# Attention over a short context: the values product with tokens on partitions, its row sums as four more columns

## The chip, the cores and the metric

The kernel runs on one core of one Trainium2 chip. The metric is the device time of the core in microseconds, the median of several runs. Its engines are TensorE (PE in the profile, its weight loads PEld), VectorE (DVE), ScalarE (ACT), GpSimd (POOL) and SyncE (SP). Each runs its own program in order, and they meet at semaphores.

## What is computed

One layer of cross-attention with 16 heads of 8 features over a context of 32 rows, then a mixture of experts: a shared one and eight routed ones, of which each token uses two, with every expert computed for every token. There are 4 batches of 512 tokens with 128 features, all in float32. Cut to what matters here:

```python
x = x + xattn(layernorm(x), ctx, ctx, mask, Wq, bq, Wk, bk, Wv, bv, Wo, bo)
x = x + ffn(layernorm(x), router_w, router_b, w_up, w_down, shared_w_up, shared_w_down)

# xattn
scores = einsum('bhqd,bhkd->bhqk', qh, kh) / sqrt(128) + mask * -1e9
attn = softmax(scores, axis=-1)             # over 32 context rows
out = einsum('bhqk,bhkd->bhqd', attn, vh)   # heads of 8 features
return out.reshape(B, S, D) @ Wo + bo
```

## The kernel before

All constants, inputs and weights are loaded once into on-chip memory. The work goes in **slots**. The experts set the beat: in each even slot from 12 on, TensorE makes the two *up* products of an expert (`up`, three fp32r passes of 512 columns each, L544, L545 and L548, into `hid`), ScalarE puts silu on them (L311), and in the odd slot three later TensorE makes its *down* product (L582: 8 f32 products, 16 passes, tokens on partitions, into `y`); VectorE adds it, weighed, to `x2` in the slot after (L517, for the first expert of a batch L509). There are 9 experts a batch, thus 18 slots, and 36 in all.

The attention of a batch is spread over the slots of the experts of the batch before. Four tables by hand, `FIRST`, `SECOND`, `THIRD` and `LATER` (L63 to L78), say in which slot, counted from the batch's `BEGINS`, each stage of batch 0, 1, 2 and 3 is issued on its engine; within a slot an engine does the experts' work first and then the stages of each batch in the order in which `attention` lists them. Batch 0 and a large part of batch 1 have no experts beside them. The stages, for a batch of 512 tokens in 4 tiles (`j`) of 128:

- `stats`, `rstd`, `apply`: the layernorm (VectorE, GpSimd). `xt`, `xcopy`: its transpose (TensorE) and copy (ScalarE). `q`, `qhi`, `qlo`: the query product and its split into two fp32r parts.
- `score`: per tile one bank with 16 heads x 32 context rows; the keys are laid out in blocks (`kblk`), so that all heads are in one product of three passes. `evac`: mask added and row maximum (VectorE, L447 and L451). `shift`: maximum subtracted (GpSimd, L272). `exp`: exponential into `prob` (ScalarE, L330).
- `rowsum`, `rsum`: sum over the context and reciprocal (VectorE, L455 and L458). `rspread`: each reciprocal repeated over its head's 8 features (ScalarE, L333). `rturn`, `rcopy`: transposed with 4 passes (TensorE, L639) and copied to `rsumt` (ScalarE, L337).
- `pt`, `ptcopy`: the probabilities of a tile transposed with 4 passes (L632), so that 4 heads x 32 context rows lie on partitions, and copied to `probt` (L341).
- `pv`: the values product (L647). For each group `g` of 4 heads the values in blocks (`vblk`, 128 x 32) are the stationary operand and the transposed probabilities (128 x 512 tokens) move; the result has the features on partitions, 32 of them a group, all in the bank `sc_a`.
- `ot`: that result times `rsumt`, on VectorE (L463). `wo`: the output projection, 4 f32 products with the tokens of `ot` stationary (L652), into `sc_b`. `x2`: the residual sum and the statistics of the second layernorm (L467, L380).
- `rstd2`, `apply2`, `x2t`, `x2hi`, `x2lo`: second layernorm, transposed (L659) and split. `logit`: the router's product, 12 fp32r passes that move 8 columns (L544, L545 and L548 into `turn_b`). `top`, `tanh`, `weigh`: the two chosen experts and their weights.

The scores of batch 2 and 3 use `sc_a` and `sc_b` again and wait for `ot_ready` of the batch before.

Of the kernel before, what the change touches and what calls it, by code (L numbers as in the profile page):

```python
# [15 lines left out]
P = 128  # L16
B, S, D = 4, 512, 128
CTX = 32
# [97 lines left out]
def xattn_moe(nc: bass.Bass, x, mask, keys_in, query_in, value_in, rows_in, w_up_t, w_down_t, pick_const, out):  # L116
    with ExitStack() as stack:
# [32 lines left out]
        vblk = sb("vblk", [P, B, D])  # L150
# [12 lines left out]
        rowsum = sb("rowsum", [P, NT, H])  # L163
        rsum = sb("rsum", [P, NT, H])
        rspread = sb("rspread", [P, NT, H, HD])
        rsumt = sb("rsumt", [D, S])
# [35 lines left out]
        rturn_done = sem("rturn_done")  # L202
# [4 lines left out]
        xnt_copied, qhi_ready, prob_ready, pt_copied, rspread_ready, rsumt_ready = sem("xnt_copied"), sem("qhi_ready"), sem("prob_ready"), sem("pt_copied"), sem("rspread_ready"), sem("rsumt_ready")  # L207
# [4 lines left out]
        stats_ready, xn_ready, qlo_ready, max_ready, rsum_ready = sem("stats_ready"), sem("xn_ready"), sem("qlo_ready"), sem("max_ready"), sem("rsum_ready")  # L212
        score_evac, rowsum_ready, ot_ready = sem("score_evac"), sem("rowsum_ready"), sem("ot_ready")
# [88 lines left out]
        def _(act):  # L302
# [10 lines left out]
            def attention(b, slot):  # L313
# [11 lines left out]
                if hi:  # L325
                    act.wait_ge(shifted_ready, NT * b + hi)
                    if b:
                        act.wait_ge(rowsum_ready, NT * (b - 1) + hi)
                        act.wait_ge(ptr_done, NT * (b - 1) + hi)
                    nc.scalar.activation(prob[:, lo:hi], score[:, lo:hi], ACT.Exp).then_inc(prob_ready, hi - lo)  # L330
                if due(b, slot, "rspread"):
                    act.wait_ge(rsum_ready, b + 1)
                    nc.scalar.activation(rspread[:, :, :, :], rsum[:, :, :].unsqueeze(3).broadcast_to([P, NT, H, HD]),  # L333
                                         ACT.Copy).then_inc(rspread_ready, 1)
                if due(b, slot, "rcopy"):
                    act.wait_ge(rturn_done, b + 1)
                    nc.scalar.activation(rsumt[:, :], sc_b[:, :], ACT.Copy).then_inc(rsumt_ready, 1)  # L337
                for j in range(NT):
                    if due(b, slot, "ptcopy", j):
# [3 lines left out]
                                             ACT.Copy).then_inc(pt_copied, 1)  # L343
                if due(b, slot, "x2hi"):
# [24 lines left out]
        def _(dve):  # L369
# [38 lines left out]
            def setup_values():  # L408
# [6 lines left out]
                nc.vector.tensor_tensor(vblk[:, :, :].rearrange("p b (g j d) -> p (b g) j d", g=NG, j=GH),  # L415
# [8 lines left out]
            def attention(b, slot):  # L424
# [16 lines left out]
                for j in range(NT):  # L441
                    if due(b, slot, "evac", j):
# [3 lines left out]
                        dve.wait_ge(s_done, NT * b + j + 1)  # L446
                        nc.vector.scalar_tensor_tensor(score[:, j], msk[:, b, j].unsqueeze(1).broadcast_to([P, H, CTX]), MASK_SCALE,  # L447
# [4 lines left out]
                lo, hi = tiles_due(b, slot, "rowsum")  # L452
                if hi:
                    dve.wait_ge(prob_ready, NT * b + hi)
                    nc.vector.tensor_reduce(rowsum[:, lo:hi], prob[:, lo:hi], AX_X, ALU.add).then_inc(rowsum_ready, hi - lo)  # L455
                if due(b, slot, "rsum"):
                    dve.wait_ge(rowsum_ready, NT * (b + 1))
                    nc.vector.reciprocal(rsum[:, :, :], rowsum[:, :, :]).then_inc(rsum_ready, 1)  # L458
# [79 lines left out]
        def _(pe):  # L538
# [47 lines left out]
            def attention(b, slot):  # L586
# [14 lines left out]
                for j in range(NT):  # L601
                    if due(b, slot, "score", j):
                        if j == 0:
# [5 lines left out]
                            if b >= 2:  # L609
                                pe.wait_ge(ot_ready, b)  # L610
# [117 lines left out]
```

## Time and profile before

| | us |
|---|---|
| runs shown | 197.72, 197.5, 199.49 (median 197.72) |
| the profiled execution's own time | 197.82 |
| its span, from first to last instruction | 195.7 |
| TensorE busy | 169.4 (87%) |
| TensorE weight loads busy | 144.3 (74%) |
| VectorE busy | 120.3 (61%) |
| ScalarE busy | 81.6 (42%) |
| GpSimd busy | 38.7 (20%) |

A profile shows for each instruction when it began and how long it took, and what released it. The mean of a matmul's duration reaches past the start of the next one, as they are pipelined; the distance between starts, or the chain of waits, tells what one costs in a stream. An f32 product is in the trace as two passes, each with its weight load; fp32r products and transposes are one pass. The granted clock of TensorE is told as a share of 2.4 GHz; 0.50 is 1.2 GHz. In names such as `y<-wdn,silu` the moving operand stands first and the stationary one second.

### The profile page before, as it was taken

What the parts mean: (1) busy time and instruction counts of PE and PEld (TensorE: products, weight loads), DVE (VectorE), ACT (ScalarE), POOL (GpSimd) and SP (SyncE); (2) the same over time, 40 slices, a digit from 0 to 9 for tenths busy, and PEclk for the clock granted to TensorE, in tenths of its full rate; (3) what the DMA queues carried; (4) which work ended last, traced back from release to release, by engine and by line L of the source; (5) the groups of instructions that cost most, each with busy time, mean ns of one, the idle gap of its engine ahead of it and who ended that gap; (6) DMA issues with size and microseconds to landing.
All of it is one profiled execution on the core that took longest, in us unless ns stands there. A gap on an engine that the chain in (4) does not pass through costs nothing.

```text
span 195.7 us, 2986 instructions
## 1 busy us (share of the span) xinstructions
PE 169.4 (87%) x1082; PEld 144.3 (74%) x1082; DVE 120.3 (61%) x386; ACT 81.6 (42%) x131; POOL 38.7 (20%) x46
## 2 busy tenths in 40 slices
PE   1259749375999999999899999998999999999992
PEld 1128517163998888898797978997988998989992
DVE  2869967689246866868484566958335638142433
ACT  3051750118337252329555443278461333343420
POOL 0623600663007122420050022620000200000000
PEclk9999997955699999999999999999999999999999
DMA  5990000000000000000100000001000000100001
GB/s 185 299 374 4 0 0 0 2 3 0 0 0 0 3 2 0 0 5 10 44 3 0 0 0 3 0 0 55 3 0 0 3 0 0 55 3 0 0 0 54
DMA packets 2557, 5.44 MB, mean 28 GB/s; under 512 B 240, under 2 KB 1264, under 8 KB 2288
## 3 DMA queue, kind: packets, MB, share of 16 engines
q1 hardware_dynamic: 2112, 4.87, 6.5%
q10 hardware_dynamic: 432, 0.40, 1.2%
q8 instruction: 8, 0.13, 0.3%
q14 instruction: 5, 0.04, 0.1%
HBM read 4.22 MB, written 1.05 MB: 27 GB/s over the span
## 4 chain that ended last, share of the span: by engine, by line
PE 71%; DVE 13%; ACT 6%; issue 4%; POOL 3%; DMA 2%; DVEq 0%; ACTq 0%; POOLq 0%
PE y L582 29%; PE hid L544 9%; PE hid L548 8%; PE hid L545 8%; PE sc_a L647 2%; DVE xn L388 2%; ACT prob L330 2%; DVE score L447 2%; POOL rstd L261 2%; DMA xin<-in_x 2%; PE turn_b L600 2%; DVE rowmax L451 1%; ACT L311 1%; PE turn_b L632 1%; DVE rowsum L455 1%
## 5 line engine op out<-in xcount | busy, mean ns | idle before, releaser
L582 PEld LDWEIGHTS y<-wdn,silu 128*128 128x128 f32 x576 | 69.9, 193 | 3.1 <-issue 0.8
L582 PE MATMUL y<-wdn,silu 128*128 128x128 f32 x576 | 70.9, 277 | 0.0
L311 ACT ACTIVATE silu<-hid 128x512 f32<-128x512 f32 x72 | 42.3, 599 | 48.8 <-PE hid L548 46.1
L517 DVE SCALAR_TENSOR_TENSOR x<-y,comb,x 128x128 f32<-128x128 f32 x128 | 35.9, 343 | 34.7 <-PE y L582 34.5
L544 PE MATMUL hid<-x2t_hi,wup_hi 128*128 128x512 f32 x72 | 32.9, 456 | 3.9 <-ACT silu L311 3.9
L548 PE MATMUL hid<-x2t_lo,wup_hi 128*128 128x512 f32 x72 | 29.3, 407 | 0.0
L545 PE MATMUL hid<-x2t_hi,wup_lo 128*128 128x512 f32 x72 | 29.1, 405 | 0.0
L272 POOL TENSOR_TENSOR score<-score,rowmax 128x512 f32<-128x512 f32 (+1 forms) x15 | 17.3, 1152 | 37.4 <-DVE rowmax L451 37.4
L544 PEld LDWEIGHTS hid<-x2t_hi,wup_hi 128*128 128x128 f32 x72 | 14.1, 196 | 8.2 <-ACT silu L311 5.0
L260 POOL TENSOR_SCALAR vareps<-mv 128x4 f32<-128x4 f32 x8 | 1.8, 230 | 76.7 <-DVE mv L383 76.7
L548 PEld LDWEIGHTS hid<-x2t_lo,wup_hi 128*128 128x128 f32 x72 | 14.1, 195 | 3.3
L545 PEld LDWEIGHTS hid<-x2t_hi,wup_lo 128*128 128x128 f32 x72 | 14.2, 197 | 2.3 <-issue 0.5
L330 ACT ACTIVATE prob<-score 128x512 f32<-128x512 f32 (+2 forms) x9 | 8.6, 961 | 11.4 <-POOL score L272 11.4
L455 DVE TENSOR_REDUCE rowsum<-prob 128x16 f32<-128x512 f32 (+2 forms) x10 | 10.0, 998 | 2.4 <-ACT prob L330 2.4
L451 DVE TENSOR_REDUCE rowmax<-score 128x16 f32<-128x512 f32 x16 | 11.0, 686 | 0.5
L388 DVE TENSOR_SCALAR xn<-xin,mv,rstd 128x128 f32<-128x128 f32 x16 | 8.9, 616 | 2.2 <-POOL rstd L261 2.2
L261 POOL TENSOR_TENSOR rstd<-vareps,minus_half 128x4 f32<-128x4 f32 x8 | 8.3, 1040 | 0.7
L388 DVE TENSOR_SCALAR xn<-x,mv,rstd 128x128 f32<-128x128 f32 x16 | 4.5, 342 | 4.4 <-POOL rstd L261 4.4
L346 ACT ACTIVATE x2t_hi<-turn_a 128x512 fp32r<-128x512 f32 x4 | 2.4, 599 | 10.4 <-PE turn_a L659 10.4
L463 DVE TENSOR_TENSOR ot<-sc_a,rsumt 128x512 f32<-128x512 f32 x4 | 2.8, 688 | 6.2 <-PE sc_a L647 6.2
L632 PE MATMUL turn_a<-cst,prob 128*128 128x128 f32 x32 | 4.9, 274 | 1.3 <-ACT prob L330 1.3
L509 DVE TENSOR_TENSOR x<-y,x 128x512 f32<-128x512 f32 x4 | 2.7, 686 | 5.2 <-PE y L582 5.2
(107 smaller groups left out, 203.0 us busy)
## 6 DMA issues: line engine op xcount, KB each, us to landing
wup<-in_w_up_t SPq DMA_DIRECT2D x1, 1152.0 KB, 8.4
wdn<-in_w_down_t SPq DMA_DIRECT2D x1, 1152.0 KB, 11.1
xin<-in_x SPq DMA_DIRECT2D x4, 256.0 KB, 8.5
out<-x SPq DMA_DIRECT2D x4, 256.0 KB, 2.0
msk<-in_mask SPq DMA_DIRECT2D x1, 256.0 KB, 8.8
cst<-in_query_in SPq DMA_DIRECT2D x1, 142.5 KB, 3.4
value_s<-in_value_in ACTq DMA_DIRECT2D x1, 132.0 KB, 3.6
rows_s<-in_rows_in ACTq DMA_DIRECT2D x1, 132.0 KB, 6.2
```

The costliest lines, as they stand in the source:

```text
L261: nc.gpsimd.tensor_tensor(rstd[:, which, :], vareps[:, which, :], minus_half[:, :], ALU.pow).then_inc(done, 1)
L272: nc.gpsimd.tensor_tensor(flat, flat, rowmax[:, lo:hi].rearrange("p j h -> p (j h)").unsqueeze(2) .broadcast_to([P, (hi - lo) * H, CTX]), ...
L311: nc.scalar.activation(silu[:, n % RING], hid[n % FC][:, :], ACT.Silu).then_inc(silu_ready, 1)
L330: nc.scalar.activation(prob[:, lo:hi], score[:, lo:hi], ACT.Exp).then_inc(prob_ready, hi - lo)
L388: nc.vector.tensor_scalar(dst[:, j, :], src[:, j, :], mv[:, which, j, 0:1], rstd[:, which, j:j + 1], ALU.subtract, ALU.mult).then_inc(done, 1)
L451: nc.vector.tensor_reduce(rowmax[:, j], score[:, j], AX_X, ALU.max).then_inc(max_ready, 1)
L455: nc.vector.tensor_reduce(rowsum[:, lo:hi], prob[:, lo:hi], AX_X, ALU.add).then_inc(rowsum_ready, hi - lo)
L517: last = nc.vector.scalar_tensor_tensor(x2[:, b, j], y[k % 2][:, j * D:(j + 1) * D], comb[:, b % 2, j, e - 1:e], x2[:, b, j], ALU.mult, AL ...
L544: nc.tensor.matmul(dst, s_hi, m_hi, start=start, stop=False)
L545: nc.tensor.matmul(dst, s_lo, m_hi, start=False, stop=False)
L548: return nc.tensor.matmul(dst, s_hi, m_lo, start=False, stop=stop)
L582: last = nc.tensor.matmul(y[k % 2][:, j * D:(j + 1) * D], silu[:, (FC * k + c) % RING, j * P:(j + 1) * P], weight(wdn, c0 + c), start=(c = ...
```

## The change

The operands of the values product change places. Now the transposed probabilities of one tile and one head group (128 x 128) are stationary, and the values in blocks move. `vblk` has 36 columns for each group: 32 of values, and 4 of constants (one for each head of the group, with ones on the rows of its context), so that columns 32 to 35 of the result are the row sums of the exponentials. The result has tokens on partitions, in 16 products of 36 columns, 8 in `sc_a` and 8 in `sc_b`. VectorE takes the reciprocals of the sums from there (two instructions) and multiplies (two) into `onorm`; TensorE turns `onorm` (stage `oturn`, 4 passes) into `sc_a`, ScalarE copies it to `ot` (`ocopy`), and the projection follows as before, on `ocopied`. The stages `rowsum`, `rsum`, `rspread`, `rturn` and `rcopy` are gone. The tables have new slots for `pt`, `ptcopy`, `pv`, `ot` and partly for `wo`.

```diff
-             shift=[3, 4, 5, 6], exp=[3, 4, 5, 6], rowsum=[5, 6, 7, 7], rsum=7, rspread=7, rturn=8, rcopy=9,
-             pt=[6, 6, 7, 8], ptcopy=[4, 5, 6, 7], pv=8, ot=8, xb=7, wo=9, x2=9, rstd2=9, apply2=9, x2t=10, x2hi=11,
+             shift=[3, 4, 5, 6], exp=[3, 4, 5, 6], pt=[6, 6, 7, 8], ptcopy=[4, 5, 6, 7], pv=8, ot=8, oturn=8, ocopy=8, xb=7, wo=9, x2=9, rstd2=9, apply2=9, x2t=10, x2hi=11,
...
-        vblk = sb("vblk", [P, B, D])
+        vblk = sb("vblk", [P, B, NG, CTX + GH])
...
                 if hi:
                     act.wait_ge(shifted_ready, NT * b + hi)
                     if b:
-                        act.wait_ge(rowsum_ready, NT * (b - 1) + hi)
...
-                if due(b, slot, "rspread"):
-                    act.wait_ge(rsum_ready, b + 1)
-                    nc.scalar.activation(rspread[:, :, :, :], rsum[:, :, :].unsqueeze(3).broadcast_to([P, NT, H, HD]),
-                                         ACT.Copy).then_inc(rspread_ready, 1)
-                if due(b, slot, "rcopy"):
-                    act.wait_ge(rturn_done, b + 1)
-                    nc.scalar.activation(rsumt[:, :], sc_b[:, :], ACT.Copy).then_inc(rsumt_ready, 1)
...
+                if due(b, slot, "ocopy"):
+                    act.wait_ge(oturn_done, b + 1)
+                    nc.scalar.activation(ot[:, :], sc_a[:, :], ACT.Copy).then_inc(ocopied, 1)
...
+                blocks = vblk[:, :, :, :].rearrange("p b g w -> p (b g) w")
+                nc.vector.tensor_copy(blocks[:, :, CTX:], cst[:, C_GROUP:C_IOTA].unsqueeze(1).broadcast_to([P, B * NG, GH]))
...
                         dve.wait_ge(s_done, NT * b + j + 1)
+                        if b:
+                            dve.wait_ge(prob_ready, NT * (b - 1) + j + 1)
...
-                    dve.wait_ge(rsumt_ready, b + 1)
-                    nc.vector.tensor_tensor(ot[:, :], sc_a[:, :], rsumt[:, :], ALU.mult).then_inc(ot_ready, 1)
+                    half = NT * NG // 2
+                    parts = [bank_[:, 0:half * (CTX + GH)].rearrange("p (n w) -> p n w", n=half) for bank_ in (sc_a, sc_b)]
+                    for i, part in enumerate(parts):
+                        last = nc.vector.reciprocal(rsum[:, i * half:(i + 1) * half], part[:, :, CTX:])
+                    own(last)
+                    for i, part in enumerate(parts):
+                        last = nc.vector.tensor_tensor(onorm[:, 2 * i:2 * i + 2].rearrange("p j (g h d) -> p (j g) h d", g=NG, h=GH),
+                                                       part[:, :, 0:CTX].rearrange("p n (h d) -> p n h d", h=GH),
+                                                       rsum[:, i * half:(i + 1) * half].unsqueeze(3).broadcast_to([P, half, GH, HD]),
+                                                       ALU.mult)
+                    last.then_inc(ot_ready, 1)
...
                             if b >= 2:
-                                pe.wait_ge(ot_ready, b)
+                                pe.wait_ge(ocopied, b)
...
-                if due(b, slot, "rturn"):
-
-                    pe.wait_ge(rspread_ready, b + 1)
-                    for j in range(NT):
-                        last = nc.tensor.transpose(sc_b[:, j * P:(j + 1) * P], rspread[:, j].rearrange("p h d -> p (h d)"), ident)
-                    last.then_inc(rturn_done, 1)
...
-                    for g in range(NG):
-                        rows = slice(g * CTX, (g + 1) * CTX)
-                        last = nc.tensor.matmul(sc_a[rows, :], vblk[:, b, rows], probt[:, g, :], start=True, stop=True)
+                    for j in range(NT):
+                        for g in range(NG):
+                            at = (j % 2 * NG + g) * (CTX + GH)
+                            last = nc.tensor.matmul((sc_a, sc_b)[j // 2][:, at:at + CTX + GH], probt[:, g, j * P:(j + 1) * P],
+                                                    vblk[:, b, g], start=True, stop=True)
                     last.then_inc(pv_done, 1)
+                if due(b, slot, "oturn"):
+                    pe.wait_ge(ot_ready, b + 1)
+                    for j in range(NT):
+                        last = nc.tensor.transpose(sc_a[:, j * P:(j + 1) * P], onorm[:, j], ident)
+                    last.then_inc(oturn_done, 1)
                 if due(b, slot, "wo"):
-                    pe.wait_ge(ot_ready, b + 1)
+                    pe.wait_ge(ocopied, b + 1)
```

What this does to the order on TensorE, at three places. A count such as x8 is of products in the program; the lines are those of each version's own code. First, TensorE in batch 0, from the third tile of its transposed probabilities to the first scores of batch 1, before:

```order
L632 MATMUL turn_a<-cst,prob 128x128 x4
L600 MATMUL hid<-xnt,cst 128x512
L632 MATMUL turn_b<-cst,prob 128x128 x4
L639 MATMUL sc_b<-cst,rspread 128x128 x4
L647 MATMUL sc_a<-probt,vblk 32x512 x4
L544 MATMUL hid<-kblk_hi,qt_hi 128x512
L545 MATMUL hid<-kblk_hi,qt_lo 128x512
L548 MATMUL hid<-kblk_lo,qt_hi 128x512
L544 MATMUL hid<-kblk_hi,qt_hi 128x512
```

The same place now:

```order
L628 MATMUL turn_a<-cst,prob 128x128 x4
L596 MATMUL hid<-xnt,cst 128x512
L628 MATMUL turn_b<-cst,prob 128x128 x4
L638 MATMUL sc_a<-vblk,probt 128x36 x8
L638 MATMUL sc_b<-vblk,probt 128x36 x8
L644 MATMUL sc_a<-cst,onorm 128x128 x4
L540 MATMUL hid<-kblk_hi,qt_hi 128x512
L541 MATMUL hid<-kblk_hi,qt_lo 128x512
L544 MATMUL hid<-kblk_lo,qt_hi 128x512
L540 MATMUL hid<-kblk_hi,qt_hi 128x512
```

The transposes of the spread reciprocals (`rspread`) are gone from ahead of the values product; the product itself is 16 products of 36 columns, and the transposes of `onorm`, which wait for VectorE, stand between it and the scores of batch 1.

Second, TensorE at the values product of batch 1, amid the experts of batch 0, before:

```order
L544 MATMUL hid<-x2t_hi,wup_hi 128x512
L545 MATMUL hid<-x2t_hi,wup_lo 128x512
L548 MATMUL hid<-x2t_lo,wup_hi 128x512
L647 MATMUL sc_a<-probt,vblk 32x512 x4
L594 MATMUL turn_a<-cst,xn 128x128 x4
L582 MATMUL y<-wdn,silu 128x128 x8
L652 MATMUL sc_b<-value_s,ot 128x128 x4
L544 MATMUL hid<-x2t_hi,wup_hi 128x512
```

The same place now:

```order
L578 MATMUL y<-wdn,silu 128x128 x8
L638 MATMUL sc_a<-vblk,probt 128x36 x8
L638 MATMUL sc_b<-vblk,probt 128x36 x8
L540 MATMUL hid<-x2t_hi,wup_hi 128x512
L541 MATMUL hid<-x2t_hi,wup_lo 128x512
L544 MATMUL hid<-x2t_lo,wup_hi 128x512
L540 MATMUL hid<-x2t_hi,wup_hi 128x512
L541 MATMUL hid<-x2t_hi,wup_lo 128x512
L544 MATMUL hid<-x2t_lo,wup_hi 128x512
L590 MATMUL turn_a<-cst,xn 128x128 x4
L578 MATMUL y<-wdn,silu 128x128 x8
L644 MATMUL sc_a<-cst,onorm 128x128 x4
```

The product moved behind the down product of its slot; an up pair and a down product stand between it and the transposes of `onorm`, and one more up pair ahead of the projection.

Third, TensorE at the first experts of batch 0, from the second chunk of the first up pair on (the last row before is the first tile of batch 1's probabilities), before:

```order
L544 MATMUL hid<-x2t_hi,wup_hi 128x512
L545 MATMUL hid<-x2t_hi,wup_lo 128x512
L548 MATMUL hid<-x2t_lo,wup_hi 128x512
L544 MATMUL hid<-x2t_hi,wup_hi 128x512
L545 MATMUL hid<-x2t_hi,wup_lo 128x512
L548 MATMUL hid<-x2t_lo,wup_hi 128x512
L544 MATMUL hid<-x2t_hi,wup_hi 128x512
L545 MATMUL hid<-x2t_hi,wup_lo 128x512
L548 MATMUL hid<-x2t_lo,wup_hi 128x512
L582 MATMUL y<-wdn,silu 128x128 x8
L632 MATMUL turn_a<-cst,prob 128x128 x4
```

The same place now:

```order
L540 MATMUL hid<-x2t_hi,wup_hi 128x512
L541 MATMUL hid<-x2t_hi,wup_lo 128x512
L544 MATMUL hid<-x2t_lo,wup_hi 128x512
L628 MATMUL turn_a<-cst,prob 128x128 x4
L540 MATMUL hid<-x2t_hi,wup_hi 128x512
L541 MATMUL hid<-x2t_hi,wup_lo 128x512
L544 MATMUL hid<-x2t_lo,wup_hi 128x512
L540 MATMUL hid<-x2t_hi,wup_hi 128x512
L541 MATMUL hid<-x2t_hi,wup_lo 128x512
L544 MATMUL hid<-x2t_lo,wup_hi 128x512
L578 MATMUL y<-wdn,silu 128x128 x8
```

That tile's four transposes moved from behind the first down product to ahead of the second up pair.

## Rows read from the trace of the kernel before

**Rows 1.** Busy time by stretch, core 0; each engine in the header's order

```profile
core 0: us, PE busy (x) PEld busy (x) DVE busy (x) ACT busy (x) POOL busy (x), PEclk, DMA share, GB/s
25.00:29.00 4.00, 1.45 (x12) 0.58 (x12) 2.61 (x6) 1.95 (x5) 0.00 (x0) 0.94 0.00 0
29.00:34.00 5.00, 5.00 (x22) 3.67 (x19) 3.29 (x6) 0.57 (x1) 0.00 (x0) 0.70 0.00 0
...
44.00:49.00 5.00, 2.81 (x7) 1.70 (x7) 4.83 (x18) 4.00 (x5) 1.60 (x2) 0.50 0.00 0
...
54.00:92.00 38.00, 38.00 (x265) 33.56 (x264) 26.92 (x92) 17.62 (x29) 10.02 (x11) 1.00 0.01 1
...
134.00:160.00 26.00, 26.00 (x188) 23.02 (x187) 13.34 (x44) 12.13 (x22) 1.27 (x2) 1.00 0.03 11
```

**Rows 2.** Chain that ended last: start us, us, what

```profile
53.62 0.44 PE turn_a L632 x4
54.05 0.23 PE hid L544
...
63.52 1.00 PE sc_a L647 x8
...
70.95 0.86 PE turn_b L600 x2
...
146.58 0.99 PE sc_a L647 x8
...
178.99 1.78 PE y L582 x16
```

**Rows 3.** Timeline, router's weight loads: start, us, engine, line, what, count

```profile
40.72 0.33 PEld L545 LDWEIGHTS turn_b<-rt_hi,x2t_lo 128*128 128x128 f32 x1
...
42.85 0.33 PEld L548 LDWEIGHTS turn_b<-rt_lo,x2t_hi 128*128 128x128 f32 x1
...
85.75 0.19 PEld L545 LDWEIGHTS turn_b<-rt_hi,x2t_lo 128*128 128x128 f32 x1
...
86.86 0.19 PEld L548 LDWEIGHTS turn_b<-rt_lo,x2t_hi 128*128 128x128 f32 x1
```

**Rows 4.** Timeline of batch 0 around its values product; same columns

```profile
23.44 1.68 DVE L415 TENSOR_TENSOR vblk<-vrep,cst 128x512 f32<-128x512 f32 x1
...
24.06 0.66 PE L632 MATMUL turn_b<-cst,prob 128*128 128x128 f32 x4
...
24.39 0.68 ACT L323 ACTIVATE qt_hi<-hid,cst 128x512 fp32r<-128x512 f32 x1
...
26.86 0.63 ACT L333 ACTIVATE rspread<-rsum 128x512 f32<-128x512 f32 x1 [1.79 <-DVE rsum L458]
...
27.40 0.58 ACT L341 ACTIVATE probt<-turn_b 128x512 f32<-128x512 f32 x1
...
27.54 0.42 PEld L639 LDWEIGHTS sc_b<-cst,rspread 128*128 128x128 f32 x4 [3.07 <-ACT rspread L333]
...
28.13 1.58 PE L647 MATMUL sc_a<-probt,vblk 128*32 128x512 f32 x8
...
29.65 0.80 PE L544 MATMUL hid<-kblk_hi,qt_hi 128*128 128x512 f32 x1
...
31.33 0.69 DVE L447 SCALAR_TENSOR_TENSOR score<-msk,hid 128x512 f32<-128x512 f32 x1 [0.88 <-PE hid L548]
...
33.97 0.69 DVE L467 TENSOR_TENSOR x<-sc_b,xb 128x512 f32<-128x512 f32 x1
```

**Rows 5.** Groups by line and form: line, engine, operation, shapes, count | busy, mean ns

```profile
L517 DVE SCALAR_TENSOR_TENSOR x<-y,comb,x 128x128 f32<-128x128 f32 x128 | 35.9, 343 | 34.7 <-PE y L582 34.5
...
L463 DVE TENSOR_TENSOR ot<-sc_a,rsumt 128x512 f32<-128x512 f32 x4 | 2.8, 688 | 6.2 <-PE sc_a L647 6.2
...
L458 DVE RECIPROCAL rsum<-rowsum 128x64 f32<-128x64 f32 x4 | 2.2, 550 | 0.1
```

**Rows 6.** Timeline, load of the second up pair, batch 0

```profile
48.23 0.29 PEld L544 LDWEIGHTS hid<-x2t_hi,wup_hi 128*128 128x128 f32 x1 [2.91 <-ACT silu L311]
```

More of the change, by code:

```diff
@@ L162, in xattn_moe @@
         prob = sb("prob", [P, NT, H, CTX])
[L163 to L166, printed above, removed]
+        rsum = sb("rsum", [P, NT * NG, GH])
+        onorm = sb("onorm", [P, NT, D])
         probt = sb("probt", [P, NG, S])
@@ L201, in xattn_moe @@
         xt_done, q_done, s_done, ptr_done, pv_done = sem("xt_done"), sem("q_done"), sem("s_done"), sem("ptr_done"), sem("pv_done")
-        rturn_done = sem("rturn_done")
+        oturn_done, ocopied = sem("oturn_done"), sem("ocopied")
         wo_done, x2t_done, logit_done = sem("wo_done"), sem("x2t_done"), sem("logit_done")
@@ L206, in xattn_moe @@
         ctxrep_ready, upw_hi = sem("ctxrep_ready"), sem("upw_hi")
-        xnt_copied, qhi_ready, prob_ready, pt_copied, rspread_ready, rsumt_ready = sem("xnt_copied"), sem("qhi_ready"), sem("prob_ready"), sem("pt_copied"), sem("rspread_ready"), sem("rsumt_ready")
+        xnt_copied, qhi_ready, prob_ready, pt_copied = sem("xnt_copied"), sem("qhi_ready"), sem("prob_ready"), sem("pt_copied")
         x2hi_ready, tanh_ready, silu_ready = sem("x2hi_ready"), sem("tanh_ready"), sem("silu_ready")
@@ L211, in xattn_moe @@
         kt_ready, kblk0_ready, vblk_ready, const_ready, upw_lo = sem("kt_ready"), sem("kblk0_ready"), sem("vblk_ready"), sem("const_ready"), sem("upw_lo")
-        stats_ready, xn_ready, qlo_ready, max_ready, rsum_ready = sem("stats_ready"), sem("xn_ready"), sem("qlo_ready"), sem("max_ready"), sem("rsum_ready")
-        score_evac, rowsum_ready, ot_ready = sem("score_evac"), sem("rowsum_ready"), sem("ot_ready")
+        stats_ready, xn_ready, qlo_ready, max_ready = sem("stats_ready"), sem("xn_ready"), sem("qlo_ready"), sem("max_ready")
+        score_evac, ot_ready = sem("score_evac"), sem("ot_ready")
         x2_ready, stats2_ready, xn2_ready, x2lo_ready = sem("x2_ready"), sem("stats2_ready"), sem("xn2_ready"), sem("x2lo_ready")
@@ L414, in setup_values @@
                 groups = cst[:, C_GROUP:C_IOTA].unsqueeze(1).unsqueeze(3).broadcast_to([P, B * NG, GH, HD])
-                nc.vector.tensor_tensor(vblk[:, :, :].rearrange("p b (g j d) -> p (b g) j d", g=NG, j=GH),
+                blocks = vblk[:, :, :, :].rearrange("p b g w -> p (b g) w")
+                nc.vector.tensor_copy(blocks[:, :, CTX:], cst[:, C_GROUP:C_IOTA].unsqueeze(1).broadcast_to([P, B * NG, GH]))
+                nc.vector.tensor_tensor(blocks[:, :, 0:CTX].rearrange("p n (j d) -> p n j d", j=GH),
                                         vrep[:, :, :].rearrange("p b (g j d) -> p (b g) j d", g=NG, j=GH),
@@ L451, in attention @@
                         nc.vector.tensor_reduce(rowmax[:, j], score[:, j], AX_X, ALU.max).then_inc(max_ready, 1)
[L452 to L458, printed above, removed]
                 if due(b, slot, "ot"):
                     dve.wait_ge(pv_done, b + 1)
-                    dve.wait_ge(rsumt_ready, b + 1)
-                    nc.vector.tensor_tensor(ot[:, :], sc_a[:, :], rsumt[:, :], ALU.mult).then_inc(ot_ready, 1)
+                    half = NT * NG // 2
[9 more added lines that the diff above has]
+                    last.then_inc(ot_ready, 1)
                 if due(b, slot, "x2"):
```

10 lines of the change are left out of this document (4 added, 6 removed).

## Prediction

> **What bounds the kernel now.** I read the table of stretches first [rows 1]. From 54 to 92 us and from 134 to 160 us TensorE is busy for the whole stretch (38.00 of 38.00, 26.00 of 26.00) at a granted clock of 1.00, that is 2.4 GHz; VectorE is busy for 26.92 and 13.34 of these, ScalarE for 17.62 and 12.13. So from about 50 us on, a microsecond that TensorE gets or is spared is a microsecond of the kernel, and what VectorE and ScalarE are spared is worth nothing. Before 50 us it is otherwise: TensorE waits in a chain through all engines (1.45 us busy of 4.00 in 25:29, 2.81 of 5.00 in 44:49, the latter at clock 0.50, 1.2 GHz). There the order of events counts. The change touches both parts: the values product of batch 0 lies at 28 us in the chain, those of batches 1, 2 and 3 in the full stretches.
>
> The chain of waits gives the prices at full clock [rows 2]. An f32 product runs as two passes, each with its own weight load. Sixteen passes of the down product (128 moving columns) take 1.78 us, 0.111 each. Two passes with 512 columns take 0.86, so 0.43 each: moving costs 0.43/512 = 0.84 ns a column, and 36 columns 31 ns. Four transposes take 0.44. An fp32r pass with 512 columns takes 0.23. The old values product has eight passes of 512 columns and takes 1.00 and 0.99 (first and last of the three in the full part), where eight times 0.43 would be 3.4: its four products write 32 partitions each and run beside each other.
>
> **What the new values product costs.** It has 16 products, so 32 passes, each of which loads 128 columns of probabilities and moves only 36 columns. No row of before has that form; the nearest are the router's passes: 128 columns loaded, 8 moved [rows 3]. In the stretch at full clock the loads of pass 2 and pass 12 start at 85.75 and 86.86: 1.11/10 = 0.111 us a pass, though moving 8 columns is next to nothing. At half clock the same distance is 2.13/10 = 0.213. So a pass with few columns goes at the pace of its load. The down passes, which load and move 128 columns, take the same 0.111, so load and move lie beside each other. Bounds: 0.031 a pass if an f32 load were hidden here and only moving counted; 0.142 if the two added up; I take 0.111, because the router's rows have the same load and less to move. Then 32 x 0.111 = 3.55 us in place of 0.99.
>
> A rule speaks against this change too: the Trainium skill, "TensorE: Matmul & The Clock Gate", Part 3, says that products with few output rows, put on 32-partition slices of the output, run in the array at the same time. The eight old passes in 0.99 us agree with it, and the change gives this up. By its three-tile speed-up of 2.38 on the 3.4 us of serial passes, the old product would cost an estimated 1.4 us and the loss be some 0.4 us smaller a batch; the trace's 0.99 decides.
>
> **The sum, part by part**, with p for the price of a pass.
> - Batches 1 to 3, TensorE: +32p - 0.99 each, so 96p - 2.97; at 0.111 it is +7.68. The four transposes of the spread reciprocals go and four of the normalised result come: 0.44 for 0.44. The output projection keeps its eight passes.
> - Does the longer chain behind the product stall TensorE there? The reciprocals and multiplies are new on VectorE. A reciprocal of 64 values a partition takes 0.550 [rows 5]; for 32 I take 0.275. A multiply of 256 from PSUM lies between 0.343 (128) and 0.688 (512), by the straight line 0.458. Two of each: 1.5 us (bounds 1.0 and 2.5). In the new order an up pair (6 x 0.23 = 1.4) and a down product (1.78) stand between product and transposes, 3.2 us, and again one of the two ahead of the projection, against a ScalarE copy of 0.58 (as at 27.40). Both are covered, even with an expert's sum (four of L517, 35.9/128 = 0.28 each, 1.1 us) ahead of them. Price: nothing; without that cover, up to 1.5 us a batch.
> - VectorE loses the row sums and the old multiply (0.688), ScalarE one copy a batch: nothing in the full stretches. The score evacuations gain a wait on the exponentials of the batch before, long done. Values setup gains a small copy; it has the time of the removed row sums ahead of it.
> - Batch 0, in the chain [rows 4]. Now the product starts at 28.13, since row sums, reciprocal and spread copy (26.86) stand ahead, and the last probability copy runs only at 27.40. Without them that copy follows the query evacuation (ends 24.39 + 0.68 = 25.07) and ends 0.58 later, at 25.65; the last transposes started at 24.06 and the value blocks were ready by 25.12, so neither is later. The product starts 2.5 us earlier, while the clock is still full (0.94 over 25:29). It ends at 25.65 + 32p = 29.2. VectorE's 1.5 us: 30.75. Then the transposes (0.44), behind which the scores of batch 1 are queued: 31.2, where they now start at 29.65. At full clock the first score takes 0.7 (now 31.33 - 29.65 = 1.68 at half clock), so its evacuation starts at 32.05 in place of 31.33. VectorE does two evacuations and two maxima before the residual sum, 33.97 - 31.33 = 2.64, so the sum stands at 34.7, not 33.97; TensorE has the projection done by 31.2 + 9 x 0.23 + 0.9 = 34.2. Cost: +0.7, or with p: 32p - 2.85. Everything later hangs on this residual sum. With the scores at half clock it is +1.4.
> - The first transposes of batch 1's probabilities (four, 0.44 at 53.62 [rows 2]) move ahead of the second up pair, where TensorE now waits 2.9 us for the silu [rows 6]: -0.44. The other moved transposes stay in full stretches.
>
> Together 128p - 6.26; at p = 0.111 it is +7.9. The profiled execution took 197.82, beside a median of 197.72: **205.8 us**.
>
> **Rivals.**
> - *Loads are hidden, p = 0.031, and it ends faster.* Then batches 1 to 3 are even, and batch 0 keeps its earlier start: 128 x 0.031 - 6.26 = -2.3, so 195.5. It breaks even at p = 0.049. For it: loads of different instructions do overlap in the trace. Against it: the router's 0.111. In the Trainium skill, "TensorE: Matmul & The Clock Gate", Back-to-back issue gap, a matmul with 1 to 64 columns takes some 60 cycles, 25 ns; by that alone an estimated 128 x 0.025 - 6.26 = -3.1, 194.7. Chance 0.04.
> - *Load and move add up, p = 0.142*: +11.9, 209.7. Against it: the down passes. For it: nothing of this form was seen. Chance 0.06.
> - *The clock falls.* The stretch at half clock around 30 us can be read from [rows 1]: 0.06 x 2 x 4 us + 0.30 x 2 x 5 us = 3.5 us, which costs 1.7 us of full-clock work. It followed a spell with 1.45 us of work in 4. Router passes ran at half clock around 41 us (0.213 a pass) without raising it, and new product passes resemble them. One fall, in batch 0 or by a later rise near 50 us: 207.5; in each product: up to 212. Against it: the router passes amid dense work (85.75) kept 2.4 GHz. Chance 0.15.
> - *The change costs nothing*, since TensorE's fullness is an artefact of modelled ends and the sum chain on VectorE paces the experts: 197.4. Against it: loads and passes follow each other without a gap at 0.111. Chance 0.03.
> - Forecast, 204 to 207.5: 0.72.
>
> **How the numbers follow.** The range is 203.0 to 209.9: it takes in the serial price and a single fall, and below, a stall or two of before that the new order covers. Left out are the hidden loads, no effect, and several falls. A measurement here tells 1% from no change, about 2 us. Faster: 0.04 (hidden loads). Same: 0.04. Slower: 0.92.
>
> **What would show it.** Step 1: the product's 32 passes in a chain row of about 3.5 us, in place of 0.99; 1.0 or 4.5 would name the rival. Step 2: it starts at about 25.6 us in batch 0, and the residual sum at 34.7. Step 3: no wait of TensorE for the result's transposes or copy after 54 us. Step 4: TensorE's busy time up by 4 x 2.5 us. Step 5: half clock as long as now; more of it is the fourth rival's place. Wrong it would be above all if p is not 0.111, as it counts 128 times.

## The result, and the profile after

| | before | after |
|---|---|---|
| median, us | 197.61 | 207.25 |
| lowest and highest of 4 | 196.61, 199.49 | 206.05, 208.83 |
| profiled execution, its span | 197.82, 195.7 | 206.95, 204.7 |
| TensorE busy | 169.4 | 178.4 |
| VectorE, ScalarE busy | 120.3, 81.6 | 112.3, 79.9 |

The ratio is 1.048 (95% interval 1.038 to 1.059): 9.6 us slower. The forecast was 205.8 with a range of 203.0 to 209.9.

The chain that ended last, of the kernel after (start us, us, what; L578 is the down product, L638 the new values product, each half of it 16 passes). It answers to [rows 2]:

```profile
26.04 1.97 PE sc_a L638 x16
28.01 2.09 PE sc_b L638 x16
...
53.21 1.78 PE y L578 x16
...
56.82 1.78 PE y L578 x16
...
60.87 1.79 PE y L578 x16
62.65 1.71 PE sc_a L638 x16
64.36 1.79 PE sc_b L638 x16
...
149.57 1.71 PE sc_a L638 x16
151.28 1.79 PE sc_b L638 x16
```

In batches 1 and 3 the product takes 1.71 + 1.79 = 3.50 us (batch 2 the same), where it took 0.99 to 1.00; in batch 0 1.97 + 2.09 = 4.06.

Busy time by stretch, which answers to [rows 1]:

```profile
core 0: us, PE busy (x) PEld busy (x) DVE busy (x) ACT busy (x) POOL busy (x), PEclk, DMA share, GB/s
25.00:29.00 4.00, 3.17 (x29) 2.96 (x27) 1.21 (x4) 0.99 (x2) 0.00 (x0) 1.00 0.00 0
29.00:34.00 5.00, 3.55 (x16) 3.12 (x16) 1.35 (x5) 1.30 (x2) 0.00 (x0) 0.54 0.01 3
...
44.00:49.00 5.00, 5.00 (x18) 4.52 (x19) 4.22 (x19) 0.99 (x2) 4.10 (x4) 0.50 0.00 0
60.00:96.00 36.00, 35.43 (x252) 32.22 (x251) 25.16 (x87) 14.50 (x24) 9.99 (x11) 1.00 0.01 3
143.00:170.00 27.00, 27.00 (x207) 25.35 (x205) 11.59 (x42) 9.99 (x18) 1.27 (x2) 1.00 0.00 1
```

TensorE is still full in 143:170 at 2.4 GHz. Two rows are new. In 29:34 the granted clock is 0.54. And in 60:96 TensorE is idle for 0.57 us, where it was busy for 38.00 of 38.00 us in 54:92 before.

Timeline of batch 0, which answers to [rows 4]:

```profile
24.81 0.69 ACT L318 ACTIVATE qt_hi<-hid,cst 128x512 fp32r<-128x512 f32 x1
25.40 0.59 ACT L328 ACTIVATE probt<-turn_b 128x512 f32<-128x512 f32 x1
...
26.04 1.97 PE L638 MATMUL sc_a<-vblk,probt 128*128 128x36 f32 x16 [0.83 <-ACT probt L328]
...
30.13 0.36 DVE L452 RECIPROCAL rsum<-sc_a 128x32 f32<-128x32 f32 x1 [3.57 <-PE sc_b L638]
30.41 0.29 DVE L452 RECIPROCAL rsum<-sc_b 128x32 f32<-128x32 f32 x1
30.73 0.42 DVE L455 TENSOR_TENSOR onorm<-sc_a,rsum 128x256 f32<-128x256 f32 x1
...
31.55 1.11 PE L644 MATMUL sc_a<-cst,onorm 128*128 128x128 f32 x4 [1.45 <-DVE onorm L455]
...
32.31 0.78 PE L540 MATMUL hid<-kblk_hi,qt_hi 128*128 128x512 f32 x1
...
33.98 0.69 DVE L441 SCALAR_TENSOR_TENSOR score<-msk,hid 128x512 f32<-128x512 f32 x1 [2.49 <-PE hid L544]
...
37.34 0.69 DVE L463 TENSOR_TENSOR x<-sc_b,xb 128x512 f32<-128x512 f32 x1 [0.64 <-PE sc_b L649]
```

The last probability copy (ScalarE, L328) follows the query evacuation directly, as the sum had it. The input landed 0.6 us later in this execution (the first statistics start at 4.44, in the trace of before at 3.85). The product starts at 26.04, 0.4 us behind the sum's 25.65, so within that. VectorE begins at 30.13 and the transposes of the result run at 31.55, 0.9 and 0.8 us behind the sum's times: the product took 4.06 us in place of 3.55. Four transposes take 1.11 us here, and then the passes of batch 1's scores start 0.43 apart in place of 0.23, and the residual sum stands at 37.34.

In the full part, the longer chain behind the product of batch 1:

```profile
67.88 0.41 DVE L455 TENSOR_TENSOR onorm<-sc_b,rsum 128x256 f32<-128x256 f32 x1
...
69.67 0.60 PE L644 MATMUL sc_a<-cst,onorm 128*128 128x128 f32 x4
...
70.31 0.60 ACT L333 ACTIVATE ot<-sc_a 128x512 f32<-128x512 f32 x1 [1.57 <-PE sc_a L644]
...
71.49 1.05 PE L649 MATMUL sc_b<-value_s,ot 128*128 128x128 f32 x8
72.58 0.69 DVE L463 TENSOR_TENSOR x<-sc_b,xb 128x512 f32<-128x512 f32 x1 [1.58 <-PE sc_b L649]
...
78.14 0.74 DVE L431 SCALAR_TENSOR_TENSOR qt_lo<-turn_b,cst,qt_hi 128x512 fp32r<-128x512 f32 x1
...
78.94 0.50 PE L540 MATMUL sc_a<-kblk_hi,qt_hi 128*128 128x512 f32 x1 [0.57 <-DVE qt_lo L431]
```

The multiply ends at 68.29 and TensorE takes up the transposes at 69.67, after its down product; the copy ends at 70.91 and the projection starts at 71.49. Neither row names a wait ahead of it. The wait comes later. The projection of batch 1 stands one slot later than before (22 in place of 21 in `SECOND`), and with it the residual sum on VectorE (72.58). VectorE then does the statistics and the second layernorm of batch 1, and only behind them the last part of the queries of batch 2 (`qt_lo`, 78.14), for which the scores of batch 2 wait 0.57 us. The same row in the trace of before has no wait:

```profile
74.75 0.48 PE L544 MATMUL sc_a<-kblk_hi,qt_hi 128*128 128x512 f32 x1
```

### The profile page after: what moved, and what is told of

It reads as the page before. It is cut to its first block, busy times and chain, and to the rows that moved or that the text cites. A ratio compares the mean times of both kernels' runs of the same rounds, so it can differ in the third digit from the quotient of the medians.

```text
span 204.7 us, 3174 instructions
## 1 busy us (share of the span) xinstructions
PE 178.4 (87%) x1178; PEld 158.3 (77%) x1178; DVE 112.3 (55%) x385; ACT 79.9 (39%) x127; POOL 38.7 (19%) x46
## 4 chain that ended last, share of the span: by engine, by line
PE 72%; DVE 11%; ACT 7%; issue 4%; POOL 3%; DMA 2%; DVEq 0%; ACTq 0%; POOLq 0%
PE y L578 25%; PE hid L540 8%; PE hid L544 7%; PE hid L541 7%; PE sc_b L638 4%; PE sc_a L638 3%; DVE xn L378 2%; POOL rstd L256 2%; ACT prob L324 2%; DMA xin<-in_x 2%; DVE stats L370 2%; DVE x L513 1%; ACT L306 1%; PE sc_b L649 1%; PE sc_a L540 1%
## 5 line engine op out<-in xcount | busy, mean ns | idle before, releaser
L578 PEld LDWEIGHTS y<-wdn,silu 128*128 128x128 f32 x576 | 68.9, 192 | 2.0
L578 PE MATMUL y<-wdn,silu 128*128 128x128 f32 x576 | 70.3, 275 | 0.0
L540 PE MATMUL hid<-x2t_hi,wup_hi 128*128 128x512 f32 x72 | 32.4, 450 | 3.1 <-ACT silu L306 3.1
L544 PE MATMUL hid<-x2t_lo,wup_hi 128*128 128x512 f32 x72 | 28.8, 401 | 0.0
L541 PE MATMUL hid<-x2t_hi,wup_lo 128*128 128x512 f32 x72 | 28.6, 397 | 0.0
L638 PEld LDWEIGHTS sc_a<-vblk,probt 128*128 128x128 f32 x64 | 7.6, 192 | 1.2 <-ACT probt L328 1.1
L638 PE MATMUL sc_a<-vblk,probt 128*128 128x36 f32 x64 | 7.6, 275 | 0.8 <-ACT probt L328 0.8
L638 PE MATMUL sc_b<-vblk,probt 128*128 128x36 f32 x64 | 8.1, 284 | 0.0
L638 PEld LDWEIGHTS sc_b<-vblk,probt 128*128 128x128 f32 x64 | 7.7, 197 | 0.0
L328 ACT ACTIVATE probt<-turn_b 128x512 f32<-128x512 f32 x8 | 4.8, 597 | 7.0 <-PE turn_b L628 7.0
```

Of the source, the lines that this page charges most:

```text
L540: nc.tensor.matmul(dst, s_hi, m_hi, start=start, stop=False)
L541: nc.tensor.matmul(dst, s_lo, m_hi, start=False, stop=False)
L544: return nc.tensor.matmul(dst, s_hi, m_lo, start=False, stop=stop)
L578: last = nc.tensor.matmul(y[k % 2][:, j * D:(j + 1) * D], silu[:, (FC * k + c) % RING, j * P:(j + 1) * P], weight(wdn, c0 + c), start=(c = ...
L638: last = nc.tensor.matmul((sc_a, sc_b)[j // 2][:, at:at + CTX + GH], probt[:, g, j * P:(j + 1) * P], vblk[:, b, g], start=True, stop=True)
```

## Experiments

### Price of a pass: 128 and 256 columns

Two kernels widen what each pass moves. The extra columns go into the result's bank, where the next product writes over them, or nobody reads them. The columns added at the end of `vblk` are set to zero once.

```diff
-        vblk = sb("vblk", [P, B, NG, CTX + GH])
+        vblk = sb("vblk", [P, B * NG * (CTX + GH) + 128])
...
-                            last = nc.tensor.matmul((sc_a, sc_b)[j // 2][:, at:at + CTX + GH], probt[:, g, j * P:(j + 1) * P],
-                                                    vblk[:, b, g], start=True, stop=True)
+                            block_at = (b * NG + g) * (CTX + GH)
+                            last = nc.tensor.matmul((sc_a, sc_b)[j // 2][:, at:at + 128], probt[:, g, j * P:(j + 1) * P],
+                                                    vblk[:, block_at:block_at + 128], start=True, stop=True)
```

> The changed kernel, with each pass of the new values product moving 128 columns in place of 36 (the 92 extra columns are written over by the next product or never read; the result is the same). Theory (a pass goes at the pace of its 128-column weight load): the 32 passes of batches 1 to 3 stay at 3.5 us, and the time stays at 207 or falls a little. Rival (moving costs something on top of the load): 92 more columns at 0.84 ns are 0.077 us a pass, 2.5 us a batch, about +10 us, 217. Second question, the clock: the clock fell to 1.2 GHz at 29.4 us, after 3.3 us of these passes. If what TensorE moves counts for the clock and not that it is busy, the clock should now hold through the product of batch 0, the scores of batch 1 run at 0.23 a pass and the residual sum of batch 0 stands at about 35 us instead of 37.3; in total about -1.5 us, 205.7. If only busy time counts, the fall stays where it is.

Measured: 206.60 us, ratio to before 1.043 (1.037 to 1.048). The chain, values product of batch 1:

```profile
61.30 1.79 PE sc_a L640 x16
63.09 1.79 PE sc_b L640 x16
```

It takes 3.58 us with 128 columns where it took 3.50 with 36. Ninety-two more columns cost 0.0025 us a pass, not 0.077, so moving does not set the pace up to 128 columns. What is left is the load of 128 columns. No run loads fewer, so a fixed price of 0.11 us for any pass with its load would show the same. The stretches of the same trace:

```profile
core 0: us, PE busy (x) PEld busy (x) DVE busy (x) ACT busy (x) POOL busy (x), PEclk, DMA share, GB/s
...
29.00:34.00 5.00, 3.55 (x25) 3.10 (x24) 1.97 (x5) 1.33 (x2) 0.00 (x0) 1.00 0.01 3
34.00:39.00 5.00, 2.30 (x15) 1.69 (x13) 3.86 (x13) 0.63 (x1) 2.69 (x3) 1.00 0.01 2
```

In this one trace the clock holds at 1.00 where it was 0.54. The residual sum of batch 0 stands at 36.00 though the product started 0.64 later than in the kernel after, so it is 2.0 us less behind it. The median gained 0.65, less than the 1.5 expected, and the intervals overlap.

With 256 in place of 128:

> As the last, with 256 columns moved a pass. Theory (the longer of load and move sets the pace): 256 x 0.84 = 0.215 us a pass, 6.9 us a batch in place of 3.5, about 220 us in all. If the pace were set by the count of passes alone: 207.

Measured: 219.82 us, ratio 1.111 (1.105 to 1.117). The chain, batch 2:

```profile
112.44 3.45 PE sc_a L640 x16
115.89 3.45 PE sc_b L640 x16
```

6.90 us for 32 passes, 0.216 each, as expected. The pace is the longer of load (0.11) and move (256 columns). 32 x 0.105 us more in each of four batches is 13.4 us, and 13.2 us lie between this median and the one with 128.

### Half the loads

```diff
-        vblk = sb("vblk", [P, B, NG, CTX + GH])
+        vblk = sb("vblk", [P, B, NG, CTX + GH], F32R)
...
-        probt = sb("probt", [P, NG, S])
+        probt = sb("probt", [P, NG, S], F32R)
```

> The changed kernel with the values product in fp32r: one pass and one weight load a product in place of two, so 16 loads a batch (its numbers are rounded more coarsely). Theory: 16 x 0.111 = 1.8 us a batch in place of 3.5, 1.7 saved four times, about 200.3 us; still 0.8 a batch above the old product. Rival (the loss does not come from the passes but from the longer chain of transposes, copies and waits behind the product): the time stays near 207.

Measured: 199.95 us, ratio 1.011 (1.006 to 1.016), 7.3 us under the kernel after. The chain, batch 2:

```profile
105.09 0.80 PE sc_a L638 x8
105.89 0.89 PE sc_b L638 x8
```

16 passes in 1.69 us, 0.106 each. The chain of reciprocals, transposes, copies and waits is the same as in the kernel after, and three quarters of the loss are gone: most of the loss is in the 16 passes a batch, each with its load, that this kernel leaves out. Four times (3.50 - 1.69) is 7.2 us. This is also the cheapest form of the new product that was run, at coarser rounding, and it is still 0.7 us a batch above the old one.

### Batch 0 and the rest apart

Both kernels hold the old and the new product and their stages; `TURNED` says which batches use the new one, with the slot tables of that version for each.

```diff
+TURNED = (0,)          # the other kernel: (1, 2, 3)
...
+                if b not in TURNED and due(b, slot, "pv"):
+                    pe.wait_ge(pt_copied, NT * (b + 1))
+                    for g in range(NG):
+                        last = nc.tensor.matmul(sc_a[g * CTX:(g + 1) * CTX, :], vblk[:, b, g, 0:CTX], probt[:, g, :], start=True, stop=True)
+                    last.then_inc(pv_done, 1)
+                elif due(b, slot, "pv"):
```

> Only batch 0 has the new values product (with its old-style tables for batches 1 to 3, which keep the old product and row sums). By the traces of before and after, batch 0's residual sum comes 2.8 us later (3.4 less the 0.6 by which the input landed later in that execution), of which the clock's earlier return near 50 us gave back about 1.3. Theory: +1.5 to +2 over before, 199.4. Rival (batch 0 cost what the sum said, 0.7, and the rest of the miss is elsewhere): 198.3.

> Only batches 1 to 3 have the new values product and the new tables, batch 0 is as before. Theory: 3 x 2.51 us of TensorE less the 0.44 of the transposes that moved into a stall, +7.1 over before, 204.7. With the last run the two parts should add up to the change's +9.0. Rival (the full stretches hold more than the passes, such as stalls for the longer chain): more than +8.

Measured: batch 0 alone 1.010 (1.004 to 1.016), +2.0 us; batches 1 to 3 alone 1.044 (1.038 to 1.051), +8.7 us. Together 10.7, against 9.6 (7.4 to 11.6) for the change. The ratio of batch 0 alone rests on three of its six executions (198.7 to 200.1). The other three took 202.2 to 202.5, and by the median of all six (201.16) batch 0 costs 3.4 us. In the trace of one of these three the clock was at half from 30.8 to 37.6 and from 41.0 to 58.1 us, so the ratio rather understates what batch 0 costs.

The 8.7 was more than the 7.1 expected. One part is the wait of the scores of batch 2 for `qt_lo`: 0.56 us in this trace, and 0.56 to 0.58 in that of every kernel with the new table of batch 1, whatever its product costs. In none with the old table do they wait. The other part is, in the profiled execution at least, the clock. It is the longest of the four (208.46). Its chain, batches 2 and 3, and its stretches:

```profile
105.47 1.71 PE sc_a L685 x16
107.17 1.79 PE sc_b L685 x16
...
147.98 1.71 PE sc_a L685 x16
149.69 2.26 PE sc_b L685 x16
```

```profile
core 0: us, PE busy (x) PEld busy (x) DVE busy (x) ACT busy (x) POOL busy (x), PEclk, DMA share, GB/s
143.00:148.00 5.00, 5.00 (x38) 4.52 (x36) 1.40 (x6) 3.06 (x6) 0.00 (x0) 1.00 0.00 0
148.00:151.00 3.00, 3.00 (x29) 3.00 (x28) 0.00 (x0) 0.60 (x1) 0.00 (x0) 0.97 0.00 0
151.00:154.00 3.00, 3.00 (x15) 3.00 (x15) 1.32 (x4) 0.00 (x0) 0.00 (x0) 0.50 0.03 5
154.00:157.00 3.00, 3.00 (x12) 2.64 (x11) 1.13 (x4) 0.16 (x1) 0.00 (x0) 0.50 0.00 0
157.00:160.00 3.00, 3.00 (x23) 2.77 (x22) 0.00 (x0) 1.52 (x3) 0.00 (x0) 0.89 0.00 0
```

In batch 2 the second half of the product takes 1.79 us; in batch 3 it takes 2.26, and the clock is at 0.50 from there until beyond 157 us, with TensorE busy the whole time. What TensorE did before the fall was 2.8 us of these passes (147.98 to 150.8), and before them up products, transposes and a down product at full clock. From the down product ahead of this spell to the one behind it the chain takes 14.00 us (144.38 to 158.38), in the kernel after 10.79 (145.96 to 156.75): the fall cost 3.2 us. Without it the span of 206.3 us would be 7.4 above that of before.

### Does the width hold the clock there too?

The kernel with batches 1 to 3 turned was run again, beside one with 128 columns a pass.

> New product in batches 1 to 3 only, each pass moving 128 columns in place of 36 (the extra ones are overwritten or never read). In the trace with 36 columns the clock fell to 1.2 GHz at 150.8 us, in the middle of the product of batch 3, and stayed there for 6.9 us, with TensorE busy all the time; its span was 206.3 where the sum of the parts gives 202.8. Theory (long runs of passes that move little can cost the clock even amid dense work, and whether they do differs from execution to execution): with 128 columns the clock holds in every execution; the passes cost 3.57 in place of 3.50 a batch, so 3 x 2.58 - 0.44 = +7.3, about 205.1 median, no execution above 206.5. Rival (the fall has nothing to do with the product's form): the same spread as with 36 columns, 205.6 to 208.5.

> The kernel with 36 columns again (new product in batches 1 to 3 only), on the same chip and with the same number of executions. Theory: two levels, one near 205.5 (mean clock 0.956 to 0.966) and one 2 to 3 us above it where the clock fell in a product (mean clock below 0.95); median 206 to 207. Rival: one level, equal to the wide version's.

| | median | executions, us | ratio to before |
|---|---|---|---|
| 36 columns | 205.46 | 204.28, 204.64, 204.88, 206.04, 206.89, 207.32 | 1.040 (1.034 to 1.045) |
| 128 columns | 205.11 | 202.90, 204.56, 204.92, 205.31, 205.65, 205.86 | 1.035 (1.030 to 1.040) |

With 128 columns none is above 205.9, with 36 three of six are. But the medians differ by 0.35 us only, and the intervals overlap. The median with 36 columns is below the 206 to 207 expected, and the two levels do not stand apart: none of its mean clocks is below 0.95. The profiled execution with 36 columns (204.64) has such a fall again, a shorter one. It comes at 149.5 us, 0.3 us behind the product of batch 3, in the down product that follows, and costs 1.6 us between the same two down products (same columns as above):

```profile
147.00:150.00 3.00, 3.00 (x27) 3.00 (x27) 0.64 (x3) 0.00 (x0) 0.00 (x0) 0.92 0.00 0
150.00:153.00 3.00, 3.00 (x14) 2.90 (x14) 1.13 (x4) 0.00 (x0) 0.00 (x0) 0.51 0.02 5
```

That of the wide kernel has none: full clock from 51.2 to 201.3 us. Three profiled executions with narrow passes in batches 1 to 3 and no fall there (the kernel after, and those with the scores first and the sums put back) show that it differs from execution to execution. Over all traces, two of 15 products of 32 narrow passes in the full part have a fall in them or right behind them. Of the nine wide ones and of the nine old ones of the traces with the old table none has. That is too few to tell: whether width prevents the fall, and whether the narrow passes cause it, stays open.

In batch 0 the clock fell at 28.8 to 30.8 us in all four traces with 36 columns in two passes, at 29.3 in the one with 36 columns in one pass, and in neither of the two with wider ones. But with the old product it fell at 27.9 to 28.5 us in three traces and not before 36.9 in two, those of the two kernels of the table above. So there too the falls come and go without the new product. The medians, +7.5 and +7.1, are near the +7.1 and +7.3 expected.

### Order in batch 0

```diff
-             shift=[3, 4, 5, 6], exp=[3, 4, 5, 6], pt=[6, 6, 7, 8], ptcopy=[4, 5, 6, 7], pv=8, ot=8, oturn=8, ocopy=8, xb=7, wo=9, x2=9, rstd2=9, apply2=9, x2t=10, x2hi=11,
+             shift=[3, 4, 5, 6], exp=[3, 4, 5, 6], pt=[6, 6, 7, 8], ptcopy=[4, 5, 6, 7], pv=8, ot=8, oturn=9, ocopy=9, xb=7, wo=9, x2=9, rstd2=9, apply2=9, x2t=10, x2hi=11,
```

> The changed kernel with the transposes of the normalised result of batch 0, and their copy, issued one slot later, behind three of batch 1's scores, so that TensorE does not stand still for VectorE's reciprocals and multiplies (1.45 us at 30.1). Theory (this stall and the clock together delay batch 0): the scores start 1.5 us earlier, but then the transposes and ScalarE's copy stand directly ahead of the projection, and it waits for the copy, 0.7 us; net -0.5 to -1.5 on the residual sum of batch 0, 206. Rival (the projection was not waiting for this): 207, or +1 if the copy now delays it more than the stall did.

Measured: 208.39 us, ratio 1.055 (1.050 to 1.060), where 206 was expected; it is not faster than the kernel after. Timeline:

```profile
34.24 1.16 PE L649 MATMUL sc_b<-value_s,ot 128*128 128x128 f32 x8 [0.69 <-ACT ot L333]
...
35.44 0.69 DVE L463 TENSOR_TENSOR x<-sc_b,xb 128x512 f32<-128x512 f32 x1 [1.48 <-PE sc_b L649]
```

The projection waits for the copy, 0.69 us, as expected, and the residual sum starts at 35.44, 1.9 us earlier than in the kernel after (1.6 when the input's landing is taken off). The first spell at half clock is half as long, from 28.8 to 32.2 us. Yet the time did not follow. In the traces the clock came back at 52.7 us here and at 49.8 in the kernel after, and the profiled execution (206.22) was the shortest of this kernel's five; for the others there is no trace. Why they lie 2 us above it is open.

### VectorE's relief

```diff
+                if slot - BEGINS[b] in (13, 14, 15, 16) and b:
+                    j = slot - BEGINS[b] - 13
+                    dve.wait_ge(prob_ready, NT * b + j + 1)
+                    nc.vector.tensor_reduce(rowsum[:, j:j + 1], prob[:, j:j + 1], AX_X, ALU.add)
```

One more line of the edit is not shown: ScalarE's exponentials also wait for the multiply of the batch before.

> The changed kernel with the row sums of batches 1 to 3 put back on VectorE, as dead work of four reductions a batch (0.68 each, 8 us in all). Theory: VectorE has room in the full stretches, so nothing, 207 within 0.5. Rival (VectorE's sums pace the experts): up to +8.

Measured: 207.17 us, against 207.25. VectorE is busy for 119.6 us in place of 112.3. Seven microseconds more of its work in the full part cost nothing, so taking them away had brought nothing.

### The part that helps, alone

```diff
-              rcopy=17, pt=[15, 17, 19, 19], ptcopy=[17, 17, 18, 19], pv=20, ot=20, xb=20, wo=21, x2=22, rstd2=21,
+              rcopy=17, pt=[13, 17, 19, 19], ptcopy=[13, 17, 18, 19], pv=20, ot=20, xb=20, wo=21, x2=22, rstd2=21,
```

> The kernel before with one stage moved as in the change: the first tile of batch 1's transposed probabilities ahead of the second up pair, where TensorE waits 2.9 us for the silu. Theory: 0.44 us less of work after the stall, 197.2. Rival (the stall does not cover it, or ScalarE's copy delays the silu that ends it): 197.6 or more.

Measured: ratio 0.9945 (0.991 to 0.998), 1.1 us less than before, where 0.4 was expected; the spans of the two profiled executions differ by 0.5 (195.7 and 195.2). Timeline:

```profile
46.14 1.05 PE L632 MATMUL turn_a<-cst,prob 128*128 128x128 f32 x4
...
48.54 0.29 PEld L544 LDWEIGHTS hid<-x2t_hi,wup_hi 128*128 128x128 f32 x1 [1.74 <-ACT silu L311]
```

The four transposes run at 46.14, while ScalarE loads its table, and the load of the second up pair then waits 1.74 us in place of 2.91 [rows 6]. This one line of the change is worth keeping, though it brings under 1%, and it is the only version here that is below both kernels.

## Why the prediction was right, and where it was not

**The price of a pass: right.** 0.111 was taken; the full part shows 3.50/32 = 0.109, with 128 columns 0.112, with 256 0.216, and half the loads took half the time. Load and move lie beside each other, so neither the hidden-load rival (0.031, faster) nor the added one (0.142) holds. For the products of batches 1 to 3 the sum said +7.68, and the rows say 3 x (3.50 - 0.99) = +7.5.

**No stall behind the product: right for the two places it looked at, wrong for a third.** TensorE does not wait for the transposes or the copy of batch 1, TensorE's busy time grew by 9.0 us where four times 2.5 were named, and the reciprocals and multiplies took 1.36 us in batch 0, where 1.5 was assumed. But "Price: nothing" left out what the later projection does to VectorE's order: the scores of batch 2 wait 0.57 us for their queries. It is a term of +0.6 that the sum does not have.

**Nothing for VectorE's relief: right**, by the run with the sums put back.

**The transposes moved into the silu's stall: right in kind, perhaps under-sized.** -0.44 was the term; alone it measured -1.1 (-0.5 to -1.7), and 0.5 between the two spans.

**Batch 0: the steps missed, and the size came out by luck.** The sum had the product start 2.5 us earlier, take 3.55 at full clock, and the residual sum stand 0.7 us later; the step that failed is "at full clock". The clock was at half from 29.4 us, 3.3 us into the product, to 36.2. The product took 4.06 us, the transposes 1.11 in place of 0.44, and the scores behind them ran at 0.43 a pass. The residual sum came 3.4 us later, 2.8 without the input's landing, against 0.7, and against the 1.4 that the text gave for scores at half clock. (The sum's first score is told as 0.7 us and counted as 0.85, half of 1.68; that is 0.15 of a microsecond.) Step 5 missed as well. The trace of before has two spells at half clock before 53 us, 28.5 to 32.0 and 38.8 to 52.4 us; the kernel after has 29.4 to 36.2 and 43.0 to 49.8. The first is longer and the second shorter. So the second up pair and the first down product ran at full clock (1.78 us for the down product in place of 2.45), and by the second down product (56.82, before 55.45) the delay was 1.4, or 0.8 without the input's landing. That is the 0.7 of the sum, but by two misses that cancelled. Why the second spell was shorter stays open.

The two spans can now be added up. 1.4 up to the second down product, 7.5 for the three products, 0.6 for the wait of the scores of batch 2, and 0.4 less for the transposes that no longer stand behind that point, make 9.1; the spans are 9.0 us apart. The forecast's +7.9 missed 1.1 of this, which is the wait (0.6) and the input's landing (0.6).

**The rival of the clock was given too low a chance, and is not settled.** At 0.15 it named a fall more in batch 0 or near 50 us, and up to one in each product. In the kernel after, half clock before 53 us lasted 13.6 us in all, against 17.1 before, so its trace shows no fall more, only a first spell twice as long. So the forecast of this rival, 207.5, lies near the median of 207.25 without what it names. Falls in the full part stand in two other traces, those of the kernel with batches 1 to 3 turned, and cost 3.2 and 1.6 us. The executions of the kernel after run from 206.05 us at a mean clock of 0.963 to 208.83 at 0.950, which fits such a fall in the longer ones, but only the one of 206.95 has a trace. How much of the 1.4 us between its median and the forecast is the clock is therefore not shown. The argument against the rival was a spell of 12 router passes amid dense work, 1.3 us long; the new product's spell is 3.5 us.

## What to carry over

Count passes with their weight loads, not columns alone: an f32 product is two passes, each with a load of its stationary operand, and a pass that loads 128 columns cost 0.109 to 0.112 us whether it moved 36 columns or 128. Turning a product so that the large operand becomes stationary multiplies the loads (here 8 passes of 512 columns that ran side by side became 32 of 36). Work taken from an engine with room, such as the row sums here, pays only where that engine is in the chain. Moving a stage by one slot also moves what the next engine does behind it: look for who waits for that (here 0.57 us). And where an execution can differ in its clock, price a stage at both levels.

## What was not expected of the hardware

TensorE's clock fell from 2.4 to 1.2 GHz while its rows show it busy without a gap. In one execution of the kernel with batches 1 to 3 turned it fell at 150.8 us, 2.8 us into the product of batch 3, after some 99 us at full clock, and came back at 157.7; in another it fell at 149.5 us, 0.3 us behind that product, and came back at 152.9. In batch 0 of the kernel after it fell at 29.4 us, 3.3 us into the product, but there TensorE had gaps shortly before (0.21 us busy between 25 and 26 us), and the trace of before has a fall at 28.5 us. With 128 columns in place of 36 in the same passes, which cost 0.003 us each, no trace has a fall in a product; what that says about the cause is open.

The Trainium skill, "TensorE: Matmul & The Clock Gate", Part 1, says that the clock follows how busy TensorE has been of late. As far as the rows of the profile tell busy from idle, the fall at 150.8 does not agree: TensorE was busy for 3.00 of 3.00 us on either side of it. The measurement decides; a full row of busy time does not assure the clock.
